# Attention passes of a graph network: the sums' lag behind the expansion set to eleven steps, and the edge factors moved ahead of the messages

**Profiler page.** How to read it: one execution, slowest core, us unless ns; L and a number is a source line. 1 busy time by engine, 2 the same in 40 slices (tenths; PEclk the granted TensorE clock), 3 DMA queues, 4 the chain that set the end, 5 groups by cost and what they waited for, 6 DMA issues and landing times.

```text
span 3582.9 us, 52138 instructions
## 1 busy us (share of the span) xinstructions
PE 2602.3 (73%) x15364; PEld 1990.6 (56%) x15364; DVE 2071.3 (58%) x4219; ACT 1555.5 (43%) x3919; POOL 2362.9 (66%) x2449
## 2 busy tenths in 40 slices
PE   3388898864444468888778888567877775877776
PEld 2377676443443345666546666346666664666665
DVE  4365555632223247777557777437767774777776
ACT  2376665420000035444264444236666633666662
POOL 0777777057777727777657777267777737777773
PEclk9998778865555569999879999659889996888997
DMA  4543343132122222222132222166666617666660
GB/s 97 82 88 80 82 83 69 76 107 53 52 52 52 52 60 62 63 62 62 50 84 62 62 62 57 40 186 185 181 184 179 184 44 206 181 182 182 177 178 28
DMA packets 351654, 360.72 MB, mean 101 GB/s; under 512 B 125198, under 2 KB 274389, under 8 KB 351381
## 3 DMA queue, kind: packets, MB, share of 16 engines
q0 software_dynamic: 89600, 211.77, 22.4%
q1 hardware_dynamic: 255638, 143.69, 15.2%
q10 hardware_dynamic: 6148, 1.93, 0.3%
HBM read 327.08 MB, written 30.26 MB: 100 GB/s over the span
## 4 chain that ended last, share of the span: by engine, by line
POOL 35%; PE 34%; issue 14%; DVE 8%; DMA 5%; ACT 2%; SPq 1%; ACTq 1%; DVEq 0%; POOLq 0%
POOL gathered_rows L532 22%; PE QX L1366 19%; POOL gathered_rows L549 13%; PE NU L1366 9%; PE MTB L1366 4%; DMA gathered_rows<-key_value_rows,src_index 2%; DVE gathered_rows L834 1%; DMA query_window<-gat_target_scores 1%; DVE sums_transposed L834 1%; PE MID L1366 1%; DVE messages L834 1%; ACTq L601 1%; DMA gathered_rows<-gcn_rows 1%; SPq L436 0%; DMA open_tiles<-end_ahead_penalty 0%
## 5 line engine op out<-in xcount | busy, mean ns | idle before, releaser
L532 POOL DMA_INDIRECT gathered_rows<-key_value_rows,src_index x832 | 816.4, 981 | 310.5 <-issue 251.9
L549 POOL DMA_INDIRECT gathered_rows<-gcn_rows,src_index x720 | 683.5, 949 | 311.9 <-issue 215.5
L834 DVE TENSOR_TENSOR sums_transposed<-sums_transposed,NU 128x512 f32 x624 | 425.5, 682 | 717.8 <-PE NU L1366 716.6
L1366 PE MATMUL NU<-gathered_rows 128*128 128x128 f32 x2496 | 492.4, 336 | 347.8 <-DMA gathered_rows<-relation_rows,src_relation_index 275.6
L1366 PEld LDWEIGHTS NU<-gathered_rows 128*128 128x128 f32 x2496 | 450.3, 241 | 399.7 <-issue 332.7
L532 POOL DMA_INDIRECT gathered_rows<-gat_rows,src_index x416 | 404.5, 972 | 209.4 <-issue 123.8
L549 POOL DMA_INDIRECT gathered_rows<-relation_rows,src_relation_index x416 | 398.5, 958 | 148.1 <-issue 126.5
L1366 PE MATMUL NU<-edge_node_onehot,messages 128*128 128x128 f32 x2496 | 455.3, 313 | 13.2 <-DVE messages L834 12.5
L794 ACT ACTIVATE gathered_rows<-iota_window,dst_in_window_by_edge 128x128 f32<-128x128 f32 x832 | 264.8, 389 | 440.3 <-PE NU L1366 436.6
L1366 PEld LDWEIGHTS NU<-edge_node_onehot,messages 128*128 128x128 f32 x2496 | 409.7, 223 | 28.4 <-issue 19.7
L1366 PE MATMUL MTB<-edge_node_onehot,edge_factors 128*8 128x128 f32 (+1 forms) x2496 | 417.2, 294 | 6.0 <-DVE extra_sums_transposed L834 5.6
(11 more groups left out here) (294 smaller groups left out, 4151.0 us busy)
## 6 DMA issues: line engine op xcount, KB each, us to landing
query_window<-query_rows SPq DMA_DIRECT2D x832, 66.0 KB
dst_in_window_row<-dst_in_window SPq DMA_DIRECT2D x156, 256.0 KB
gathered_rows<-key_value_rows,src_index POOLq DMA_INDIRECT x832
relation_rows<-gathered_rows SPq DMA_DIRECT2D x25, 512.0 KB, 2.6
gathered_rows<-gcn_rows,src_index POOLq DMA_INDIRECT x720, 2.5
dst_in_window_row<-src_place_and_block SPq DMA_DIRECT2D x28, 256.0 KB, 4.8
gathered_rows<-gat_rows,src_index POOLq DMA_INDIRECT x416
query_window<-gat_target_scores SPq DMA_DIRECT2D x416, 2.0 KB
```

The lines of the kernel that those rows point to most:

```text
L532: pool.indirect_dma_start(out=rows_of(a, s)[:, t, :], out_offset=None, in_=a["table"], in_offset=bass.IndirectOffsetOnAxis(ap=srcI[:, TPG ...
L549: pool.indirect_dma_start(out=linear_rows(p["k"], k)[:, t, :], out_offset=None, in_=p["table"], in_offset=bass.IndirectOffsetOnAxis(ap=p[" ...
L834: return dve.tensor_tensor(o, x, y, op)
L1366: return pe.matmul(o, l, r, start=start, stop=stop)
```

**Starting point.**

- time, median of 3 runs: 3592.62 us (3584.68 to 3599.36)
- the profiled execution's own time, and its span: 3584.9 us, 3582.9 us
- PE (TensorE) busy: 2602.3 us, 73%
- DVE (VectorE) busy: 2071.3 us, 58%
- ACT (ScalarE) busy: 1555.5 us, 43%
- POOL (GpSimd) busy: 2362.9 us, 66%

**Reference program.**

```python
alpha = jnp.einsum('ehc,ehc->eh', q[dst], kj) / jnp.sqrt(jnp.asarray(C, x.dtype))
amax = jax.ops.segment_max(alpha, dst, num_segments=n)
p = jnp.exp(alpha - amax[dst])
denom = jax.ops.segment_sum(p, dst, num_segments=n)
w = p / denom[dst]
msg = (vj * w[..., None]).reshape(-1, H * C)
out = jax.ops.segment_sum(msg, dst, num_segments=n)
```

**Modification.**

`LAG` goes from 12 to 11: messages, one-hots, node sums, their addition and the rescaling of a chunk each stand one step earlier against the expansion. A pass has one step less. The first messages of a chunk now fall in the third step after the chunk (r = 2), the step in which its maxima are subtracted and its exponentials taken. So `factors` is issued in that step ahead of `messages`; before, it came behind the messages of that step, which were the last of the chunk before.

```diff
-    LAG = 12
+    LAG = 11
...
-                SECOND = {0: tile_scans, 1: segment_maxima, 2: factors, LAG - GPC: rescale}
+                SECOND = {0: tile_scans, 1: segment_maxima, LAG - GPC: rescale}
                 for s in range(last_step):
...
                     if r in FIRST and 0 <= c < NCH:
                         FIRST[r](c)
+                    if r == 2 and 0 <= c < NCH:
+                        factors(c)
                     if 0 <= s + 1 - LAG < NG:
                         messages(s + 1 - LAG, 0, TPG)
                     if r in SECOND and 0 <= c < NCH:
                         SECOND[r](c)
```

**Outcome.** Change in run time: -0.24%.

The changed kernel takes 3582.38 us (median of 20 runs, 3574.35 to 3595.57); the kernel before, measured beside it, takes 3590.43 us (20 runs, 3576.89 to 3605.44). The ratio is 0.9976 with a 95% interval of 0.9965 to 0.9987: faster by 0.24%, some 8 us.

What follows compares the result with a forecast made beforehand. GpSimd's row gathers were taken to limit the three attention passes. From 3592.6 us, 7 us for the three ends and some 2 us for the ring, with nothing lost, gave 3584 us, range 3572 to 3597 us.

Steps and rivals of the forecast that it cites:

- The pace of the passes: In the three attention passes GpSimd's four gathers take 5.0 us a group, 520 us a pass; the change takes nothing from that.
- The ends: After each attention pass's last gather, one step fewer of lagging sums at 2.38 us; three passes give 7 us.
- The stall: Once in eight steps VectorE stands about 1.0 us for the exponentials before the factors; idle time absorbs it, nothing lost.
- The strongest way to the other side: VectorE's stall not absorbed: 39 chunks at 1.0 us, less 7 us, give 3625 us; slower by over 0.5% had chance 0.06.
- The ring: Slots released one step earlier in the two passes with 15 slots let gathers run five steps ahead, winning some 2 us.

**Why the prediction was right, and which term of it was not.**

**The main cause.** The gain of 8 us (3590.43 to 3582.38 us, ratio 0.9976) comes from the shorter lag, through the shorter end of each of the three attention passes. While a pass runs, GpSimd's gathers set the pace, about 5 us for a group of four, and the sums have time to spare. After the last gather nothing overlaps with the sums that lag behind, and the next stage waits for them. With a lag of eleven steps one step fewer of them is left, 2.39 us long, in three passes 7.2 us. Four measurements carry this:

- With the order of factors and messages changed and the lag left at twelve, the kernel took 1.0011 of the time before (0.9996 to 1.0026): no gain, so it comes from the lag.
- With the lag at eleven but each gather held back by one group, so that the ring was released as late as before, it took 0.9972 (0.9957 to 0.9986): all of the gain, so it is not the ring.
- With lags of 15, 13 and 13, five steps more at the three ends, it took 1.0036 (1.0019 to 1.0053), or 12.9 us more by the ratio, 2.6 us a step. The interval allows 1.4 to 3.8 us a step; the change itself gave 8.6 us (0.24% of 3590 us) for three, 2.9 us a step, with an interval of 1.6 to 4.2, and 2.39 us lies within both.
- In the profiles, the three ends (from a pass's last gather to its last sum) took 116.3, 110.8 and 112.5 us together in the three kernels with a lag of eleven, 126.3 and 119.7 us in the two with twelve, and 136.3 us with the five steps more.

**The pace of the passes.** The prediction said that GpSimd, at 1.25 us for a gather and 5.0 us for a group, limits the passes and that nothing is taken from that. Right: in 400 us of the second pass GpSimd had 304 gaps of 0.3 us before and 307 after. The Trainium skill, "DMA: Bandwidth & Descriptors", section "SWDGE vs HWDGE vs iDMA", says that the descriptors of DMAs issued from GpSimd, indirect ones too, are made in software on that engine. The traces agree in that GpSimd is busy some 0.95 us with each gather.

**The ends.** The prediction gave the three ends 7 us, from 2.38 us a step. That is the size measured, within the intervals. What it didn't see is that an end is not made of such steps alone. Its first three steps hold the scan of the last chunk, which hops between VectorE and TensorE, and over the first 20 us TensorE had a granted clock of 0.59 to 0.83 on average in these two profiles, between its levels of 1.2 and 2.4 GHz. It had waited in the steps before, where a group comes only once in 5 us. The six matmuls of a group take 1.49 us at the lower level and 0.83 us at the upper one. So one end moved by 0.3 us, where the clock fell from 0.83 to 0.66, and another by 5.2 us, where it rose from 0.59 to 0.73.

**The stall.** The prediction said that VectorE would stand about 1.0 us in each chunk for the exponentials, and that this is absorbed. Right: 0.98 us in the chunk read, 9.0 us for ten in 400 us, where they were 3.9 before. GpSimd never waited for it: in none of the three passes did a gather behind the first have more than 0.5 us of idle time before it. The strongest way to the other side, 3625 us by a stall that isn't absorbed, did not come.

**The ring: the step that failed.** The prediction added 2 us for slots released one step earlier, from 2.4 us of waits for messages. These were no waits. All eight were 0.3 us long, as long as the gap ahead of every other gather; the messages' signal only happened to fall into the gap. With the earlier release taken back the kernel kept all of its gain, so the term is nothing that these runs can show. So the forecast of 3584 us, 9 us less than before, was close in part by luck: 7 of them have a cause, and the interval of the measured gain, 4.7 to 12.6 us, can't tell 7 from 9. The ring does limit the passes once the lead is short: with the gathers held to two steps ahead of the messages, in place of five, the changed kernel took 3635.99 us, 51 us over the kernel before, with waits for messages of 33.4 us in 400 and up to 3.6 us each.

**What stays open.** How much more than 7.2 us the shorter lag gives. Two kernels that differ in the lag alone, both with the new order and the same lead for the gathers, took 3589.91 us at twelve steps and 3572.67 us at eleven, by their ratios to the kernel before some 14 us apart. In their profiles the ends make up 8.9 us (119.7 and 110.8 us), and the passes up to their last gathers 7.3 us (1613.1 and 1605.8 us), by longer gathers. With that goes a second question: whether the new order costs a few us by longer gathers. With the order alone changed and the lag at twelve, the mean gather of the second pass was 999 ns in its profile and 982 ns in the kernel before, which is 7 us in a pass of 416; but the changed kernel has the same order and 984 ns over the second and third passes, and no run here tells what sets it.

**What to carry to other kernels.**

In a software pipeline whose pace is set elsewhere, count a step of lag at the end of each pass, at the length of a step that has nothing to overlap with (2.39 us here, not the 5 us of a step in the middle). A wait in the table counts only if it is longer than the gap which the engine has ahead of the same instruction anyway; compare its longest with the longest of the rows put down to "issue". A ring's lead can cost nothing for several steps and then much: here nothing showed from five steps down to three, and 51 us over the kernel before at two. Before trading slots or lag, find the longest delay that the lead must cover, here the steps around a chunk's scores.

**What the runs showed of the hardware that was not expected.**

The row gathers on GpSimd do not have a fixed length: the median is 0.95 us, but in each pass of 416 some 20 to 50 took over 1.1 us, single ones over 2 us, and their mean over a pass differs between kernels that gather the same rows: 972 and 983 ns in the first pass, 982 and 999 ns in the second. With 1248 gathers on the path, 10 ns in the mean is 12 us, more than the whole gain of this change. In the two profiles with equal spans the passes up to their last gathers were 6.5 us longer after the change, and that hid most of the 10.1 us that the ends gave.
